# Routing by an inverse list, scatter and gather per expert slot, and a linear form of the tridiagonal recurrence

## What was changed

The three blocks routing, experts and finish become one.

- The embedding block no longer fills the sorted list with zeros (26 DMAs of SyncE, which waited for them at the end of that block).
- In the mix block, SyncE stores each token's normalised row and its residual row side by side (448 numbers, 1792 bytes) in token order.
- Routing builds 0/1 tables (which slot, which line of the slot) on VectorE, and 32 fp32 matmuls of 78 columns turn them into the inverse list: for each line of each slot the token's row and its top_p. Six 512-column matmuls, whose result nobody reads, stand ahead of them.
- Each slot gathers its rows with one indirect DMA. After the second layer VectorE adds the bias, takes the product with Wv and the clip for v, multiplies by top_p and adds the residual; GpSimd scatters v (4 bytes a row) and the rows back to token order, two indirect DMAs a slot. From slot 4 on VectorE also makes one of the 32 counting passes per slot.
- The weights of a slot come as 6 pieces a partition (1668 bytes each) and not as one of 10008 bytes. A table of 65 x 6144 fp32 is loaded during the slots.
- The recurrence runs as products (three-term, no division in a round), 26 rounds of 3 operations on 128x64 and 128x128 tiles, with the ratios taken at the end. Meanwhile TensorE runs 26 matmuls of 512 columns that nobody reads. The features are then added with 12 matmuls of 512 columns and 12 adds on VectorE.

```diff
...
-                slots = io["sorted_x"].rearrange("(a p three) d -> a p (three d)", p=P, three=3)
-                for a in range(SLOTS // 3):
-                    sp.dma_start(slots[a][:, 0:2 * D], zero[:, :]).then_inc(zeroed, 16)
-                    sp.dma_start(slots[a][:, 2 * D:3 * D], zero[:, 0:D]).then_inc(zeroed, 16)
-                sp.wait_ge(zeroed, 32 * (SLOTS // 3))
...
+                    sp.wait_ge(dve_done, q * DVE3 + 1 + START)
+                    sp.dma_start(io["x_rows"][here, 2 * P:2 * P + D].rearrange("(t p) d -> p t d", p=P), H[:, at, :]).then_inc(mem["x_stored"], 16)
+                    sp.wait_ge(xq_kept, q + 1 + START)
+                    sp.dma_start(io["x_rows"][here, 0:D].rearrange("(t p) d -> p t d", p=P), XN2[:, at, :]).then_inc(mem["x_stored"], 16)
+                    sp.dma_start(io["x_rows"][here, D:2 * P].rearrange("(t p) d -> p t d", p=P), XN2[:, at, P:D]).then_inc(mem["x_stored"], 16)
...
+LEN, WARM = 2, 24
+SPAN = TB
+WIN = SPAN + 2 * WARM
+ROUNDS = WARM + LEN
...
+                def weights(s):
+                    e = sp.value_load(mem["tile_expert"][0:1, s:s + 1], min_val=0, max_val=E - 1)
+                    if s >= DEEP:
+                        sp.wait_ge(biased, s - DEEP + 1)
+                    sp.dma_start(w[:, s % DEEP, :].rearrange("p (k n) -> p k n", k=WPARTS),
+                                 io["experts"][bass.ds(e, 1), :, :, :].rearrange("o k p n -> (o p) k n")).then_inc(w_in[s % DEEP], 16)
...
+                sp.wait_ge(table_ready, 1)
+                weights(0)
+                weights(1)
+                sp.wait_ge(sT_ready, 1)
+                sp.dma_start(io["score_rows"].rearrange("b (t p) -> (b t) p", p=P), sT[:, :]).then_inc(s_out, 16)
+                weights(2)
+                weights(3)
+                sp.wait_ge(s_out, 16)
+                for b in range(B):
+                    sp.dma_start(mem["score_all"][:, b, :], io["score_rows"][b:b + 1, :].broadcast_to([P, S])).then_inc(s_out, 16)
+                sp.dma_start(mem["score2"][:, :, :], io["score_rows"].rearrange("b (p j) -> p b j", p=P)).then_inc(s_out, 16)
+                sp.wait_ge(mem["x_stored"], 16 * (3 * NQ + 9))
+                for s in range(DEEP, SLOTS):
+                    weights(s)
+                    if s in W_AT:
+                        cols = slice(W_AT[s] * NT * D // 4, (W_AT[s] + 1) * NT * D // 4)
+                        sp.dma_start(blocks[:, cols], io["feature_blocks"][:, cols]).then_inc(blocks_in, 16)
...
+                sp.wait_ge(v_out, 16 * SLOTS)
+                sp.wait_ge(edge_out, 32)
+                for b in range(B):
+                    src = bass.AP(tensor=io["potential"].tensor, offset=b * BROWS + PAD - WARM, ap=[[SPAN, P], [1, WIN]])
+                    sp.dma_start(win[:, b, :], src).then_inc(win_in, 16)
+                for u in range(2):
+                    sp.wait_ge(y_out[u], 16 * len(range(u, SLOTS, 2)))
+                for n in range(4):
+                    b, part = divmod(n, 2)
+                    sp.dma_start(Y[:, 8 * n:8 * n + 8, :], token_rows("y_rows", b)[:, 8 * part:8 * part + 8, :]).then_inc(y_in[n], 16)
...
+                def gather(s):
+                    if s >= DEEP:
+                        pool.wait_ge(t_full, s - DEEP + 1)
+                        pool.wait_ge(y_ready, s - DEEP + 1)
+                    pool.indirect_dma_start(xs[:, s % DEEP, :], None, io["x_rows"][:, :],
+                                            bass.IndirectOffsetOnAxis(source[:, s:s + 1], 0)).then_inc(x_in[s % DEEP], 16)
...
+                pool.tensor_tensor(sends[:, :, 1, :], in_slot[:, :, :], top_p[:, :].unsqueeze(2).broadcast_to([P, NT, SLOTS]), ALU.mult).then_inc(top_sent, 1)
+                pool.wait_ge(mem["x_stored"], 16 * (3 * NQ + 9))
+                pool.wait_ge(source_ready, 1)
+                for s in range(DEEP):
+                    gather(s)
+                pool.wait_ge(index_ready, 1)
+                for s in range(SLOTS):
+                    pool.wait_ge(v_ready, s + 1)
+                    pool.indirect_dma_start(io["potential"][:, :], bass.IndirectOffsetOnAxis(index[:, s:s + 1], 0), v[:, s:s + 1], None).then_inc(v_out, 16)
+                    pool.wait_ge(y_ready, s + 1)
+                    pool.indirect_dma_start(io["y_rows"][:, :], bass.IndirectOffsetOnAxis(index[:, s:s + 1], 0), ys[:, s % 2, :], None).then_inc(y_out[s % 2], 16)
+                    if s + DEEP < SLOTS:
+                        gather(s + DEEP)
...
+                for n in range(6):
+                    pe.matmul(PSB[:, 7, :], ident[:, :], mem["VALL"][:, 0:8, 0:64], start=True, stop=True)
+                pe.wait_ge(slot_ready, 2)
+                pe.wait_ge(top_sent, 1)
+                for t in range(NT):
+                    if t % QUAD == 0:
+                        pe.wait_ge(line_ready, t // QUAD + 1)
+                    mm = pe.matmul(inverse, in_line[:, t, :], sends[:, t, :, :].rearrange("p a s -> p (a s)"), start=t == 0, stop=t == NT - 1)
+                mm.then_inc(sent, 1)
...
+                pe.wait_ge(blocks_in, 64)
+                pe.wait_ge(win_in, 32)
+                for n in range(26):
+                    pe.matmul(PSB[:, n % 2, :], ident[0:FEATS + 1, :], blocks[:, 0:512], start=True, stop=True)
+                pe.wait_ge(g_ready, 1)
+                pe.transpose(PSB[0:FEATS + 1, 7, 0:P], g[:, :], ident[:, :]).then_inc(gT_full, 1)
+                pe.wait_ge(gT_ready, 1)
+                pe.wait_ge(blocks_in, 64)
+                for n in range(OUTS):
+                    if n >= 7:
+                        pe.wait_ge(row_ready, n - 6)
+                    pe.matmul(PSB[:, n % 7, :], gT[:, :], blocks[:, 512 * n:512 * n + 512], start=True, stop=True).then_inc(feat_full, 1)
...
+                dve.tensor_tensor(in_slot[:, :, :], lines[:, 0:SLOTS].unsqueeze(1).broadcast_to([P, NT, SLOTS]),
+                                  slot_f[:, :].unsqueeze(2).broadcast_to([P, NT, SLOTS]), ALU.is_equal).then_inc(slot_ready, 1)
...
+                dve.tensor_tensor(sends[:, :, 0, :], in_slot[:, :, :], token[:, :].unsqueeze(2).broadcast_to([P, NT, SLOTS]), ALU.mult).then_inc(slot_ready, 1)
+                for q in range(NQ):
+                    at = slice(QUAD * q, QUAD * q + QUAD)
+                    dve.tensor_tensor(in_line[:, at, :], lines[:, :].unsqueeze(1).broadcast_to([P, QUAD, P]),
+                                      line_f[:, at].unsqueeze(2).broadcast_to([P, QUAD, P]), ALU.is_equal).then_inc(line_ready, 1)
...
+                dve.wait_ge(sent, 1)
+                dve.tensor_copy(source[:, :], inverse[:, 0:SLOTS]).then_inc(source_ready, 1)
+                k.chain(dve, dve.scalar_tensor_tensor(out=pad[:, :], in0=inverse[:, 0:SLOTS], scalar=0.0, in1=spare[:, :], op0=ALU.is_equal, op1=ALU.mult))
+                dve.tensor_tensor(index[:, :], pad[:, :], inverse[:, 0:SLOTS], ALU.add).then_inc(index_ready, 1)
...
-                def finish(s):
+                def rows_out(s):
+                    dve.wait_ge(down_done, s + 1)
+                    if s >= 2:
+                        dve.wait_ge(y_ready, s - 1)
+                        dve.wait_ge(dve_done, dotted[s - 2])
+                    dve.tensor_tensor(yb[:, s % 2, :], ybank(s), w[:, s % DEEP, ATB2:ATB2 + D], ALU.add).then_inc(biased, 1)
+                    dve.wait_ge(biased, s + 1)
+                    dotted.append(k.on(dve.tensor_tensor_reduce(prod[:, s % 2, :], yb[:, s % 2, :], wv[:, :], 1.0, 0.0, ALU.mult, ALU.add, vraw[:, s:s + 1])))
+                    dve.wait_ge(dve_done, k.n)
+                    k.chain(dve, dve.tensor_scalar(vlow[:, s:s + 1], vraw[:, s:s + 1], tp[:, s:s + 1], bv[:, 0:1], ALU.mult, ALU.add))
+                    dve.tensor_scalar(v[:, s:s + 1], vlow[:, s:s + 1], -V_MAX, V_MAX, ALU.max, ALU.min).then_inc(v_ready, 1)
                     if s >= 2:
                         dve.wait_ge(y_out[s % 2], 16 * (s // 2))
-                    dve.wait_ge(down_done, s + 1)
-                    dve.tensor_tensor(ys[:, s % 2, :], ybank(s), w[:, s % DEEP, ATB2:ATB2 + D], ALU.add).then_inc(y_ready, 1)
-
+                    dve.scalar_tensor_tensor(out=ys[:, s % 2, :], in0=yb[:, s % 2, :], scalar=tp[:, s:s + 1], in1=xs[:, s % DEEP, 2 * P:2 * P + D],
+                                             op0=ALU.mult, op1=ALU.add).then_inc(y_ready, 1)
...
+                    rows_out(s)
+                    if s >= 4 and s - 4 < NT:
+                        if s == 4:
+                            dve.wait_ge(s_out, 64)
+                        count_above(dve, mem, above, ranked, s - 4)
...
+                for s in range(ROUNDS):
+                    one, two = state[:, s, :, :, :], state[:, s + 1, :, :, :]
+                    now = drive[:, 0, s, :, :]
+                    now = bass.AP(tensor=now.tensor, offset=now.offset, ap=[list(now.ap[0]), [2 * BL * (2 * ROUNDS - 1 - 2 * s), 2], [1, 2 * BL]])
+                    dve.wait_ge(dve_done, fresh)
```

(130 more changed lines are left out.)

434 lines of the change are left out of this document (188 added, 246 removed).

## The program it belongs to

```python
probs = jax.nn.softmax(x @ Wg + bg, axis=-1)            # x: layernorm of h
top_p = jnp.max(probs, axis=-1)
comb = jax.nn.one_hot(jnp.argmax(probs, -1), E) * top_p[..., None]
h_ = jax.nn.gelu(jnp.einsum('bnd,edh->ebnh', x, W1) + b1[:, None, None, :])
y = jnp.einsum('ebnh,ehd->ebnd', h_, W2) + b2[:, None, None, :]
ffn_out = jnp.einsum('ebnd,bne->bnd', y, comb)
v = jnp.clip(ffn_out @ Wv + bv, -3.0, 3.0)
scores = jax.nn.sigmoid(x @ Wm + bm)                    # mask: the K_KEEP best scores of a sequence
# forward and backward over the sequence, complex: a_i = (v_i - 1i) - 1 / a_(i-1)
# G_ii = 1 / (a_i + b_i - d_i)
gr, gi = _bk_gii(v)
feats = jnp.clip(jnp.stack([gr, gi], -1) * mask[..., None], -10.0, 10.0)
return h + ffn_out + bk_scale * (feats @ Wo + bo)
```

## The kernel as it stood

| | before |
|---|---|
| median of 3 runs | 1339.11 us (1334.68 to 1344.07) |
| the profiled execution | 1334.91 us, span 1333.2 us |
| busy: TensorE, VectorE, ScalarE, GpSimd | 964.9 us (72%), 878.9 us (66%), 557.2 us (42%), 307.6 us (23%) |
| DMA | 116.49 MB, mean 87 GB/s |
| routing block | about 925 to 988 us |
| experts block | about 988 to 1178 us |
| finish block | about 1182 us to the end |
| a slot in the experts block: xs_t copy 128x256, bias add 128x192 on VectorE | 425 ns and 358 ns |
| landing of a slot's weights, of its result store | 7.9 us, 6.3 us (medians from issue) |

### Profiler output for the unedited kernel

One profiled execution on the slowest core, in us unless ns is written; L12 is line 12 of the kernel. 1 busy time (PEld: TensorE's weight loads), 2 busy tenths in 40 slices (PEclk: granted clock), 3 DMA queues, 4 the chain that ended last, 5 costly groups with the idle time before them and its releaser, 6 DMA issues. The chain is left out here.

```text
span 1333.2 us, 19272 instructions
## 1 busy us (share of the span) xinstructions
PE 964.9 (72%) x6955; PEld 507.9 (38%) x6955; DVE 878.9 (66%) x2058; ACT 557.2 (42%) x825; POOL 307.6 (23%) x379
## 2 busy tenths in 40 slices
PE   3978899889888988888888986886019999920000
PEld 3763223223222322322222224775019999920000
DVE  3848878888888898887788741324661111159987
ACT  6121435656656675674467883222003333300000
POOL 5431212124213223313400001000621111135100
PEclk9875868989989999997899997566559999975555
DMA  6451102102201211220300000000339999921003
GB/s 142 121 164 55 45 25 64 45 2 74 84 21 45 89 45 31 80 67 19 114 12 2 2 2 5 0 0 0 128 140 321 330 327 336 332 57 56 15 0 96
DMA packets 64683, 116.49 MB, mean 87 GB/s; under 512 B 19701, under 2 KB 50890, under 8 KB 59218
## 3 DMA queue, kind: packets, MB, share of 16 engines
q1 hardware_dynamic: 58114, 102.05, 23.0%
q0 software_dynamic: 6480, 13.28, 3.8%
HBM read 88.43 MB, written 26.85 MB: 86 GB/s over the span
## 5 line engine op out<-in xcount | busy, mean ns | idle before, releaser
L738 DVE TENSOR_REDUCE piece_max<-PSB 128x1 f32<-128x512 f32 (+2 forms) x960 | 519.9, 604 | 93.9 <-PE PSB L656 50.5
L711 ACT ACTIVATE probs<-PSB 128x1024 f32<-128x1024 f32 x480 | 414.4, 896 | 267.3 <-PE PSB L676 264.7
L656 PE MATMUL PSB<-KT,QT 48*128 48x512 f16 (+2 forms) x960 | 303.2, 378 | 71.1 <-DVE piece_max L738 52.6
L676 PE MATMUL PSB<-QT,KT 50*128 50x512 f16 x960 | 285.3, 367 | 6.5 <-ACT probs L711 6.0
L692 PE MATMUL PSB<-probs,VG 128*32 128x512 f32 (+3 forms) x1920 | 240.4, 574 | 0.3 <-POOL probs L633 0.3
L656 PEld LDWEIGHTS PSB<-KT,QT 48*128 48x128 f16 x960 | 78.0, 95 | 341.0 <-DVE piece_max L738 276.3
L633 POOL TENSOR_SCALAR_AFFINE_SELECT probs<-probs 128x512 f32<-128x512 f32 x96 | 60.9, 634 | 401.0 <-ACT probs L711 401.0
L1163 ACT ACTIVATE hidden<-PSB,expert_w 128x128 f32<-128x128 f32 x234 | 64.8, 375 | 120.1 <-PE PSB L1134 120.1
L676 PEld LDWEIGHTS PSB<-QT,KT 50*128 50x128 f16 x960 | 77.1, 96 | 49.7 <-ACT probs L711 45.1
L659 PE MATMUL PSB<-masks,mask_rows 64*128 64x128 bf16 x384 | 86.2, 234 | 0.0
L1143 PE MATMUL PSB<-expert_w,hidden 128*128 128x192 f32 x468 | 82.6, 326 | 0.0
(11 more groups left out here) (233 smaller groups left out, 1250.5 us busy)
## 6 DMA issues: line engine op xcount, KB each, us to landing
expert_w<-in_experts SPq DMA_DIRECT2D x39, 1251.0 KB, 7.9
rope<-in_rope SPq DMA_DIRECT2D x24, 512.0 KB, 3.7
parts<-rotated_split SPq DMA_DIRECT2D x48, 256.0 KB, 2.3
QT<-parts SPq DMA_DIRECT2D x144, 32.0 KB, 1.8
KT<-parts SPq DMA_DIRECT2D x144, 32.0 KB, 1.9
xs<-sorted_x SPq DMA_DIRECT2D x39, 96.0 KB, 5.5
sorted_y<-ys POOLq DMA_DIRECT2D x39, 96.0 KB, 6.3
out_h<-out_rows SPq DMA_DIRECT2D x8, 384.0 KB, 2.6
```

The costliest lines, as they stand in the source:

```text
L656: mm = pe.matmul(bank[:, 0:w], QT[at, r % 2, pr, q0:q0 + P], KT[at, r % 2, pr, k0:k0 + w], start=True, stop=kc != c)
L676: mm = pe.matmul(sbank(pr)[:, par, q0:CH], KT[at, r % 2, pr, j * P:(j + 1) * P], QT[at, r % 2, pr, c * CH + q0:(c + 1) * CH], start=True, ...
L711: act.activation(probs[:, step % NBUF, 2 * pr:2 * pr + 2, q0:CH], sbank(pr)[:, :, q0:CH], ACT.Exp, scale=1.0 / HD ** 0.5).then_inc(p_full, 1)
L738: dve.tensor_reduce(tops[:, h * CT + qt, kc:kc + 1], ring(item)[:, 0:piece_width(c, qt, kc)], AX.X, ALU.max).then_inc(ring_free, 1)
```

## Expected

Bounds before: routing by GpSimd scatters and VectorE passes, experts by TensorE with DMA close behind, finish by a serial chain. Sum: 1339 - 36 - 2 + 12 - 104 = 1209, set to 1205 us for store overlap, range 1180 to 1235.

## On the chip

New time over old: 1.023, so slower.

The changed kernel takes 1372.42 us (median of 4 runs, 1360.94 to 1382.94) against 1336.89 us before (1333.84 to 1344.07): a ratio of 1.023, 95% interval 1.015 to 1.031. It is slower, where 1205 us was forecast. Its profiled execution took 1372.53 us, span 1370.4 us, against 1333.2 us before.

A forecast was written before the change was run, and what follows sets the result against it.

The forecast's parts named there:

- A slot of 4.85 us: Expert slots: added VectorE work, DMA bytes and indirect DMAs raise a slot from 4.5 to 4.85 us, 12 us in all.
- The strongest way to be slower: Expert slots: result buffers wait for scatters queued behind weights and gathers; 8.7 us a slot, 1360 us; chance of slower 0.02.
- Routing, 36 us less: Routing: tables, small matmuls and a gather replace scatters and counting passes; first expert matmul near 960 us, 36 us less.
- The zero writes, 2 us less: Embedding block: dropping the writes of zeros to the sorted list saves 2 us.
- The finish, 52 us: After the last slot: v and windows, recurrence, ratios, twelve matmuls and last store take about 52 us, 104 less.

## Afterwards

### Why the prediction was wrong

The kernel got 2.3% slower (medians 1372.4 us against 1336.9), and the main cause is the stage of the 39 expert slots, which went from 180 to 312 us in the traces: +132 us, where the forecast had +12. Of these 132 us, 80 go when the scatters of v are left out and 38 more when there are eight gather buffers too; the 14 that stay are about what was forecast.

- **The scatters of v.** Each slot scatters 128 numbers of 4 bytes to the places of its tokens in one list of 4 bytes a token. With the 38 scatters ahead of the last one left out (the list holds zeros instead, and the output is not the reference's), the kernel takes 1286.0 us, 86 us less, enough to turn the result round by itself; with eight gather buffers in place of four they are worth 78 us (1328.7 to 1250.5). Beside those 1250.5 us, it isn't the extra indirect DMA (one of 512-byte rows in its place: 1254.6 us) nor the 4 bytes alone (the same numbers written to a list of 512 bytes a token: 1248.5 us), but that the small writes fall close together. (The list of 512 bytes a token also lies elsewhere in HBM; a dense one at another place was not tried.) With them in the kernel, some packets of weights and of gathered rows take 1 to 5 us where their medians are 0.07 and 0.21 us, and in one stretch of 50 us the DMA engines are busy 0.89 of the time at 179 GB/s, where the kernel before had 0.94 at 329 GB/s.
- **The lead of the gathers.** A slot's row buffer now also holds the residual, which is read last of all, when the slot's result is made. With four buffers the gather for slot s+4 is therefore issued only after the result of slot s, while TensorE wants it ahead of the second layer of slot s+2. Before, the buffer was free after its transposes. Eight buffers take 44 us off with the scatters of v in place and 36 us without them.

A third loss is at the end: the 26 matmuls beside the recurrence, whose result nobody reads, run from 1300.5 to 1345.2 us at half clock, the features are ready at 1325.3 us, and the transpose waits behind them. Without them the kernel takes 1350.1 us, 20 us less by the ratios.

The steps of the forecast one by one:

- *A slot of 4.85 us.* This is the step that failed: a slot took 8.0 us. The forecast priced the three indirect DMAs by GpSimd's time to issue them (about 1.2 us each, which held: 0.98 us and 0.3 us between) and the DMA load by bytes (+7%). Neither what small writes close together do to the other transfers nor how early a gather can be issued was in the sum. Where the scatters of v are spread out and the buffers are eight, a slot takes 5.0 us: the terms that the sum did have, VectorE's work with the counting pass in it and the bytes, were sized well. The lead could have been read from the code ahead of time, by asking for each buffer which reader frees it.
- *The strongest way to be slower.* A time of 1360 us was named for slots of 8.7 us, through result buffers waiting for scatters behind weights and gathers. The time was near (1372.4 us), but not for that reason. The result rows did land later (after 9.7 us in the stretch of the slots, 6.3 us before), yet VectorE waited for a result buffer only once, for 4.1 us; the engine that waited was TensorE, for gathers: 86.5 us in 26 waits. With a chance of 0.02 for slower it was much too cheap: the forecast itself said that this stage had no room, and three new kinds of transfer went into it.
- *Routing, 36 us less.* It was 24 us: the first expert matmul came at 972.6 us and not at 960. The destinations were known at 943.9 us, 937.5 before (5 us of that lie ahead of the routing, whose first operation stands at 930.2 us, 925.1 before). The tables took 10 us and not 7; one of 128x1248 took 3.55 us, begun beside a GpSimd operation of 2.28 us and over 1.3 us after its end, where another of that size took 1.46 us alone; whether GpSimd or the kind of operation makes the difference was not tried. The first gather took 6 us and not 4. The 32 small matmuls ran for 13.9 us at a granted clock of 0.50, 10 us of it after the tables' end, about the room that the sum had left.
- *The zero writes, 2 us less.* Nothing to be seen: attention starts at 104.3 us, at 103.3 before. TensorE's wait at that point fell from 4.8 to 1.2 us, and what stands before it ran later in this execution.
- *The finish, 52 us.* From the last expert matmul to the end it took 86 us (157 before); the forecast's own terms add up to 49. The recurrence was right: 0.72 us a round. The unread matmuls add 20 us, the twelve matmuls take 20.9 us at half clock where 11 at full clock was taken (20 at half had been named), and the windows arrive 14 us after v is ready where 8 was taken.
- *Weights in six pieces* were given no cost, rightly in the kernel before, which with them takes 1339.4 us against 1340.7. With eight buffers, one piece was 17 us quicker than six (1311.6 to 1328.7 us); that isn't explained.

### What to carry to other kernels

Ask of every indirect scatter how close together its targets fall: the cost does not show on the scatter, but on other transfers, as DMA engines that are busy at a lower rate. Here small elements kept 512 bytes apart, or rows of 512 bytes in their place, cost nothing to be seen; a kernel that then reads its v back from such a list, and so gives the right output, was not measured. When a buffer gets a new, later reader, redo the count of how many slots ahead its refill can be issued. And a mean packet time says little: the same packets in the kernel before, or the median beside the mean, told a fixed cost from a few long stalls.

### What the runs showed of the hardware

- 128 writes of 4 bytes, once per slot, into a list of 17 KB with 4 bytes a token held the DMA rate of the core at 250 GB/s, and the same writes to a list with 512 bytes a token left it at 328 GB/s (eight gather buffers in both). Where on the way to memory the delay arises was not tried: the runs tell close targets from distant ones, and not a shared line from a shared bank, nor one stretch of HBM from another. The Trainium skill, DMA: Bandwidth & Descriptors, section Specifications, says that transfers under 512 B make the DMA engine read, modify and write. By that rule alone the spread writes should cost as much as the close ones, and here they cost nothing to be seen (1248.5 us with them, 1250.5 without): the measurement decides.
- TensorE was busy for 25.00 of the 25 us from 1320 to 1345 us with fp32 matmuls of 65 rows and 512 columns, and its granted clock was 0.50 (the 1.2 GHz level) throughout and in the twelve matmuls behind; in the slots of the kernel before it was 1.00 (2.4 GHz) with 50.00 of 50 us busy on matmuls of mostly 128 rows. The Trainium skill, TensorE: Matmul & The Clock Gate, Part 1, has a busy array at 2.4 GHz; these 66 us don't agree. Nor do the 32 small matmuls of the routing, of 128 rows and 78 columns on 0/1 tables: 13.91 of 13.91 us busy from 950.3 us on, at 0.50. Whether the shapes or the data (an identity, and tables that are mostly zeros) make the difference was not tried.

```profile
1320.00:1345.00 25.00, 25.00 (x31) 9.67 (x29) 4.81 (x25) 0.00 (x0) 0.00 (x0) 0.50 0.00 0
```
